# Eight node batches instead of seven in a two-layer graph kernel: last batch of four tiles, second-layer chains in two pieces

**Profiler page.** How to read it: one execution, slowest core, us unless ns; L and a number is a source line. 1 busy time by engine, 2 the same in 40 slices (tenths; PEclk the granted TensorE clock), 3 DMA queues, 4 the chain that set the end, 5 groups by cost and what they waited for, 6 DMA issues and landing times.

```text
span 2095.6 us, 61236 instructions
## 1 busy us (share of the span) xinstructions
PE 1578.9 (75%) x22006; PEld 1266.9 (60%) x22006; DVE 1285.3 (61%) x3584; ACT 858.4 (41%) x2162; POOL 1496.0 (71%) x1589
## 2 busy tenths in 40 slices
PE   4777677776776667777777787778778878988886
PEld 3555455555555556555655666667666766777775
DVE  8876555756557565576555675565765556566244
ACT  4554343444435344344433443443543434444111
POOL 6777777777777777777777777777777777777510
PEclk8888788888789888898888998999888989999888
DMA  5544443434335454454444444554444444554891
GB/s 130 153 145 146 144 138 95 137 125 133 115 102 150 146 155 127 147 158 140 119 139 135 137 134 147 147 151 116 132 131 133 134 123 126 172 166 152 308 336 30
DMA packets 190197, 301.54 MB, mean 144 GB/s; under 512 B 65654, under 2 KB 121899, under 8 KB 183759
## 3 DMA queue, kind: packets, MB, share of 16 engines
q1 hardware_dynamic: 93832, 168.05, 22.5%
q0 software_dynamic: 50112, 51.41, 12.6%
q10 hardware_dynamic: 45959, 78.20, 12.2%
HBM read 188.19 MB, written 109.32 MB: 142 GB/s over the span
## 4 chain that ended last, share of the span: by engine, by line
POOL 55%; issue 24%; PE 12%; DMA 4%; DVE 2%; ACT 1%; ACTq 1%; POOLq 1%; DVEq 0%; SPq 0%
POOL gathered_rows L733 55%; DMA gathered_rows<-in_x,idx 3%; PE sums_ps L1178 1%; PE node_ps L1154 1%; PE types_ps L1154 1%; PE sums_ps L1154 1%; PE coefs_ps L1277 1%; PE sums_ps L1255 1%; PE coefs_ps L1244 1%; PE dense_ps L1154 1%; PE sums_ps L1191 1%; PE sums_ps L1307 1%; DMA x_table<-x_nodes 1%; PE dense_ps L1277 0%; ACT acc_room L874 0%
## 5 line engine op out<-in xcount | busy, mean ns | idle before, releaser
L733 POOL DMA_INDIRECT gathered_rows<-in_x,idx x1559 | 1476.3, 947 | 481.2 <-issue 468.2
L1178 PE MATMUL sums_ps<-gathered_rows,chunk_factors 128*32 128x64 f32 x3118 | 141.4, 256 | 381.6 <-issue 191.0
L1763 DVE TENSOR_TENSOR first_room<-first_room,dve_ps 128x1024 bf16<-128x1024 bf16 x585 | 365.3, 680 | 0.0
L1178 PEld LDWEIGHTS sums_ps<-gathered_rows,chunk_factors 128*32 128x32 f32 x3118 | 78.4, 124 | 404.0 <-issue 194.7
L953 ACT COPY room<-dense_ps 128x294 f32 x390 | 169.0, 433 | 314.1 <-PE dense_ps L1154 263.0
L953 ACT COPY room<-node_ps 128x294 f32 x390 | 168.9, 433 | 269.9 <-PE node_ps L1154 156.2
L1757 DVE TENSOR_TENSOR first_room<-dve_ps,first_room 128x1960 bf16<-128x1960 f16 (+2 forms) x260 | 238.8, 939 | 0.0
L1154 PE MATMUL dense_ps<-first_room 128*128 128x245 bf16 x1170 | 216.2, 298 | 27.1 <-DVE first_room L1763 27.1
L1154 PE MATMUL sums_ps<-first_room 128*128 128x245 bf16 (+1 forms) x1170 | 234.0, 312 | 0.0
L1785 DVE TENSOR_TENSOR dve_ps<-coefs_ps,edges 128x32 f32<-128x32 f32 x196 | 38.9, 198 | 307.1 <-PE coefs_ps L1139 301.6
L1842 DVE TENSOR_TENSOR acc_room<-acc_room,sums_ps 128x88 f32 x196 | 47.9, 245 | 291.3 <-PE sums_ps L1191 275.3
(11 more groups left out here) (313 smaller groups left out, 2572.8 us busy)
## 6 DMA issues: line engine op xcount, KB each, us to landing
acc_room<-block_table ACTq DMA_DIRECT2D x189, 374.5 KB
block_table<-room SPq DMA_DIRECT2D x11, 2621.5 KB
type_rows<-in_edge_type SPq DMA_DIRECT2D x260, 96.0 KB
gathered_rows<-in_x,idx POOLq DMA_INDIRECT x1559
block_table<-room SPq DMA_DIRECT2D x9, 2247.0 KB
block_table<-room SPq DMA_DIRECT2D x9, 1872.5 KB
first_room<-block_table SPq DMA_DIRECT2D x42, 374.5 KB, 6.8
block_table<-room SPq DMA_DIRECT2D x10, 1498.0 KB
```

What stands on the lines that cost most here:

```text
L733: pool.indirect_dma_start(gathered_rows[:, s, j, 0:D], None, rows, bass.IndirectOffsetOnAxis(ap=idx[:, s, j:j + 1], axis=0)).then_inc(rows ...
L1178: last = nc.tensor.matmul(parts_ps[lane:lane + LANE, D * k:D * k + D], chunk_factors[:, q, c, :], rows, start=True, stop=True)
L1763: last = nc.vector.tensor_tensor(lo_hot[:, w, q0:q1, :, :], lo_hot[:, 2, q0:q1, :, :], part_of_weights(w), ALU.mult)
```

**Starting point.**

| | us |
|---|---|
| median of three runs | 2099.34 |
| lowest, highest | 2098.63, 2105.05 |
| profiled execution, its own time | 2097.98 |
| its span, first to last instruction | 2095.6 |
| busy in the span: PE, PEld | 1578.9, 1266.9 |
| busy: DVE, ACT, POOL | 1285.3, 858.4, 1496.0 |

**Computes.**

```python
def _L0_gnn_ref(h, weight, w_comp, bias, edge_norm, src, dst, etype):
    coeff = w_comp[etype]                                # 32 edge types, 4 bases
    msg_b = jnp.einsum('ei,bio->ebo', h[src], weight)
    msg = jnp.einsum('ebo,eb->eo', msg_b, coeff) * edge_norm[:, None]
    return jax.nn.relu(jax.ops.segment_sum(msg, dst, num_segments=N) + bias)

def _L1_gnn_ref(x, edge_index, edge_weight, W, b):       # with a loop of weight 1 at each node
    norm = deg_inv[dst] * ew
    return jax.ops.segment_sum(norm[:, None] * (x @ W)[src], dst, num_segments=N) + b

x = _layernorm(x + _L0_gnn_ref(x, ..., src, dst, edge_type_32))
x = _layernorm(x + _L1_gnn_ref(x, edge_index, edge_weight, L1_gnn_W, L1_gnn_b))
```

**Change tried.**

- **Batches.** Seven of 7 tiles become eight of 7, 7, 7, 7, 7, 6, 4 and 4 tiles (`BATCH_TILES`). Everything that ran over `b * BATCH` runs over `FIRST_TILE[b]`. Batches are turned at iterations 11, 20, 29, 39, 48, 56 and 61 (57 was the sixth and last).
- **Plan.** The quotas become 3, 2, 2 units a step from iteration 50, and 3, 3, 3 from iteration 58 on. From `AHEAD_FROM` on, units of newly entered blocks come ahead of the waiting ones. Units in the loop rise from 189 (1,323 tiles) to 208 (1,385 tiles). Late units rise from 80 (560 tiles, 19 partial sums) to 121 (484 tiles, 6 partial sums), all of four tiles; `LEFT_OVER` has 54, `REST` still 67. Of the late ones 12 and 2 (6 and 1) come before the last sums of gathered rows.
- **Slots.** A late slot holds 5 tiles (`LATE_SLOT`, 535 words). SyncE issues the first nine late loads (219.1 KB each) ahead of the last block's store, into the half of `room` that block 63 has left. Early slots are 6, of which the sixth is open only once batch 6 is turned (`FREED_BY`), so five serve iterations 58 to 62, where six did from 59.
- **Chains.** `take_y` no longer takes statistics. `begin_norm_of_y` does that with `begin_norm` and stands one unit behind. `OVER_AT` is 32 (20), so the gathered sums stand behind the 33rd unit of `REST`. The transforms stand after units 35, 39, 43, 47, 51, 57 and 64.

```diff
-BATCH = 7
-BATCHES = TILES // BATCH
+BATCH_TILES = (7, 7, 7, 7, 7, 6, 4, 4)
+BATCHES = len(BATCH_TILES)
+FIRST_TILE = [sum(BATCH_TILES[:b]) for b in range(BATCHES + 1)]
...
-TURNED_AT = (11, 20, 29, 39, 48, 57)
+TURNED_AT = (11, 20, 29, 39, 48, 56, 61)
...
-QUOTA = {1: (1, 1, 1), 2: (1, 1, 1), 3: (2, 1, 2), 4: (2, 1, 2), 5: (3, 2, 3)}
+QUOTA = {1: (1, 1, 1), 2: (1, 1, 1), 3: (2, 1, 2), 4: (3, 2, 2), 5: (3, 3, 3), 6: (3, 3, 3)}
+AHEAD_FROM = 5
+FREED_BY = [min(b for b in range(BATCHES) if FIRST_TILE[b + 1] * P >= (v + 1) * SLOT) for v in range(EARLY_SLOTS)]
...
-LATE_FIRST = 6
-LATE_SECOND = 7
+SLOTS = 28
+LATE_FIRST = 12
+LATE_SECOND = 14
 TURN_AT = REST_AT
 COMPLETES = [max(n for n, (b, _, _) in enumerate(REST) if b < at) for at in TURNED_AT]
-OVER_AT = 20
-TRANSFORM_AFTER = [max(n + 2, OVER_AT + 3 * b + 3) for b, n in enumerate(COMPLETES)]
+OVER_AT = 32
+TRANSFORM_AFTER = [max(n + 2, OVER_AT + 4 * b + 3) for b, n in enumerate(COMPLETES)]
 TAKE_AFTER = [n + 2 for n in TRANSFORM_AFTER]
-NORM_AFTER = [n + 4 for n in TRANSFORM_AFTER]
+BEGIN_AFTER = [min(n + 1, len(REST) - 1) for n in TAKE_AFTER]
+NORM_AFTER = [min(n + 3, len(REST) - 1) for n in TAKE_AFTER]
...
+                    if i == ITERS - 1:
+                        for u in range(LATE_AT, LATE_AT + n_room_slots):
+                            load_unit(sp, u)
                     store_block(i, i)
...
-                nc.vector.tensor_tensor(h_nodes[:, ts, :], h_nodes[:, ts, :], y_room, ALU.add).then_inc(h_step, 1)
+                nc.vector.tensor_tensor(h_nodes[:, ts, :], h_nodes[:, ts, :], y_room[:, 0:n, :], ALU.add).then_inc(h_step, 1)
+
+            def begin_norm_of_y(b):
+
                 dve.wait_ge(h_step, b + 1)
                 take_stats(1, b)
+                begin_norm(1, b)
...
                     if n in TAKE_AFTER:
                         b = TAKE_AFTER.index(n)
                         take_y(b, y_ps[b % 2])
-                        begin_norm(1, b)
+                    if n in BEGIN_AFTER:
+                        begin_norm_of_y(BEGIN_AFTER.index(n))
                     if n in NORM_AFTER:
                         end_norm(1, NORM_AFTER.index(n))
```

More of the change, by code:

```diff
@@ L95, with batches_done @@
 REGISTERS = 16
+def batches_done(b):
+    return sum(at <= b for at in TURNED_AT)
 def tiles_done(b):
-    return BATCH * sum(at <= b for at in TURNED_AT)
+    return FIRST_TILE[batches_done(b)]
 def first_hots():
@@ L123, in plan_visits @@
         if last and i == TURNED_AT[last] + 2:
-            for b in apart(range(OPEN[last])):
-                entered = last == 1 or b >= OPEN[last - 1]
-                first = tiles_done(b) // BATCH if entered else last
-                waiting += [(b, k, entered and k == first and first > 0) for k in range(first, last + 1)]
+            seen = 0 if last == 1 else OPEN[last - 1]
+            of_entered = [(b, k, k == batches_done(b) > 0) for b in apart(range(seen, OPEN[last])) for k in range(batches_done(b), last + 1)]
+            of_seen = [(b, last, False) for b in apart(range(seen))]
+            waiting = of_entered + waiting + of_seen if last >= AHEAD_FROM else waiting + of_seen + of_entered
         for s in range(U):
```

156 lines of the change are left out of this document (82 added, 74 removed).

**Estimate beforehand.** GpSimd's indirect transfers were taken to bound the loop, VectorE the chains; summed tail terms ended the span at 2078.9 instead of 2095.6, 16.7 us off, giving a median of 2083 (0.8% faster), 8-in-10 range 2074 to 2094.

**After the run.** The edit saved 0.52% of the run time.

| | before | after |
|---|---|---|
| median, us (five runs each) | 2099.39 | 2089.16 |
| lowest, highest | 2098.63, 2105.05 | 2087.99, 2091.63 |
| profiled execution: own time, span | 2097.98, 2095.6 | 2089.16, 2087.3 |

The ratio is 0.9948, with a 95% interval from 0.9935 to 0.9961. The change brings 0.5%, where the prediction said 0.8% (2083). It lies inside the range and on the right side, but a third of the gain is missing. In the spans, which the sum was made of, 8.3 us were gained instead of 16.7.

The account below looks back on a forecast made before the run.

Parts of the forecast that it names:

- 40 left-over units and the turning, to `REST`: Behind the last batch's transform: 11 units at 1.2 GHz, 11.1 us; 29 at VectorE's pace, 13.3 us; turning 0.5 us.
- 33 units of `REST`: Units ahead of the gathered sums, 0.46 us each at VectorE's pace (range 0.42 to 0.55): 15.2 us.
- four periods of seven tiles: Second-layer chains: VectorE is the bound, `take_y` starts 7.0 us apart, up to the fifth at 2049.4.
- the period before the six-tile chain: Second-layer chains, from the fifth `take_y`: 3.93 + 1.30 + six additions and a load (2.2) = 7.4 us.
- last chain and store: End of the kernel: last chain of four tiles 5.2 us, then 3.3 us for the store, ending at 2078.9.
- I take the loop at nothing: GpSimd hides it: First-layer loop: added TensorE work fits its spare 2.75 us in 30; cost 0, range -2 to +3 us.
- VectorE busy or loading registers without a gap: Expected sign in the chains: VectorE without a gap from 2021 to 2075 us, TensorE idle half of it.
- 1, TensorE as the bound at 1.2 GHz: Chains: low clock makes a period 7.1 us on TensorE, worst case 2089 us; chance 0.12.
- 2, the loop falls behind: Loop, iterations 58 to 62: unit loads land late and lag adds up, 2108 at 2.5 us late; chance 0.07.
- 3, the loads bound the tail: Tail: small loads cost 0.96 us each as before, lasting to 2024; 2093 to 2094 us, no change; chance 0.09.
- 4, not seen: Gathered sums: GpSimd's rows still land behind unit 33; 9 us later needed for 1 us loss; no chance of its own.
- The Trainium skill's rule against small loads: Late loads: transfers of 1 MiB and more advised; its fit gives 2.5 us per small load, 112 loads 280 us.

Follow-up runs that it names:

- e1: Changed kernel with VectorE's bias addition for the last batch issued one iteration earlier; 2085.14 us, ratio 0.9930 to the kernel before.
- e2: Changed kernel with GpSimd's eight `preset` additions issued behind its last gathers instead of ahead; 2085.04 us, ratio 0.9933 to the kernel before.
- e4: Changed kernel with ScalarE's unit loads spread within a step, one behind each chunk copy; 2078.94 us, ratio 0.9904 to the kernel before.
- e6: e5_both with VectorE's second-layer chains in one piece, statistics directly behind `take_y`; 2080.04 us, ratio 0.9912 to the kernel before.
- e12_shared: e5_both with 30 left-over units moved among REST's of the same four blocks, so one register load serves eight; 2073.73 us, ratio 0.9873.
- e5_both: Changed kernel with both the earlier bias addition of e1 and the spread loads of e4; 2079.91 us, ratio 0.9910 to the kernel before.
- e9_seven: e5_both with seven batches of seven tiles and their unit plan, as in the kernel before; 2080.73 us, ratio 0.9907 to the kernel before.
- e10_before_over32: Kernel before with only the gathered sums moved behind unit 33 of REST and transforms four units apart; 2084.30 us, ratio 0.9928.
- e8_over20: e5_both with the gathered sums back behind unit 21 of REST, transforms following accordingly; 2088.03 us, ratio 0.9950 to the kernel before.

**Why the prediction was right in sign and half wrong in size.**

| step of the sum | forecast, us | after, us | difference |
|---|---|---|---|
| last transform of layer one begins | 1971.35 | 1979.88 | +8.5 |
| it takes | 3.6 | 2.0 | -1.6 |
| 40 left-over units and the turning, to `REST` | 24.9 | 22.3 | -2.6 |
| 33 units of `REST` | 15.2 | 16.9 | +1.7 |
| gathered sums | 3.6 | 3.6 | 0 |
| to the first `take_y` | 2.8 | 3.7 | +0.9 |
| four periods of seven tiles | 28.0 | 27.7 | -0.3 |
| the period before the six-tile chain | 7.4 | 9.1 | +1.7 |
| the next two | 13.6 | 13.3 | -0.3 |
| last chain and store | 8.5 | 8.7 | +0.2 |
| end of the span | 2078.9 | 2087.3 | +8.4 |

**The step that failed is "I take the loop at nothing: GpSimd hides it" and, with it, "cost 0, in a range of -2 to +3 us".** All of the missing 8.4 us lies there. Behind that point the sum of 107.6 us is right to 0.2. The term's own range ended at +3 and it measured +8.5; that the whole stayed inside 2074 to 2094 is due to the width that other terms gave the range, not to this one. I had counted TensorE's room (2.75 us in 30) and not ScalarE's, which issues the loads of the units in the loop: ten transfers at 0.33 to 0.47 us in one step. The lag of some 4 us (1961.21 for 1957.23), of which they are the greater part, was half of it. It pushed VectorE's bias addition behind GpSimd's additions, a second cost that the prediction didn't have at all. e1 and e2 show the second, e4 both. With both gone the transform begins at 1970.18 and the span is 2079.4, near the forecast of 2078.9. That agreement is in part luck: this profiled execution is the slowest of e4_spread's four, and its median, 2078.94, is 3.8 us better than the 2082.7 that the sum gave.

**Behind it, errors cancel.** TensorE's clock was back at 1975.39 (0.56 us a unit, 0.98 at 1970.34), ahead of the last transform; TensorE had been at work on units from 1970.34 on. Up to `REST` it was low again from 1982 to 1985 only. I had it low to 1986. That is -4.2 us in two rows. `REST` took 0.51 us a unit instead of 0.46, in the stated 0.42 to 0.55: the groups of four are 1.86 us apart, 0.465 a unit, but once TensorE stood 1.17 us within a unit for nothing that the profile shows.

**The chains: right.** `take_y` starts 6.9 us apart for 7.0, the cut changes nothing that the medians show (e6), and the last chains fit to 0.3 us. "VectorE busy or loading registers without a gap" was not quite so: in the period before the six-tile chain TensorE stood 2.49 us and then transformed for 2.83 us at 1.2 GHz, while VectorE waited.

**The waits.** TensorE waits for no gathered rows in `REST`, as forecast, and nowhere for `unit_loaded`.

**The rivals.** 1, TensorE as the bound at 1.2 GHz: the clock did fall, but cost only the 1.7 us of that one period. 2, the loop falls behind: it did, yet by another mechanism than a load that lands late, and by 4 us and not 25; this is the rival that I should have worked out on every engine. Its own sum doesn't come out either: 29 us less two is 27 and not 25, and the time equals the kernel before at about 1.9 us late and not 2.3. 3, the loads bound the tail: no, 219.1 KB at 387 GB/s (2006 to 2020) are 0.57 us a load, and e12_shared runs at 0.405 us a unit without a wait, on the lead of the slots. 4, not seen. The Trainium skill's rule against small loads ("DMA: Bandwidth & Descriptors"), given no weight, was close to having none: queued loads of 219.1 KB moved 387 GB/s, 89% of the 436 by which the page reckons. Its fit and its table are for transfers issued by GpSimd, which I hadn't said; these come from SyncE. A small effect is there: from 2006 to 2020, with the DMA engines full, the small loads of e5_both moved 383 GB/s and the large ones of e9_seven 406, and TensorE waited for neither.

**What I did not ask** is which part brings the gain. The sum was made in the new order and never split. e10_before_over32 gets 15 us with two lines, e9_seven shows the batches at nothing once those lines are in, and e8_over20 why the place of the sums matters.

**What to carry to other kernels.**

When a change adds work in a loop that another engine bounds, count the room of every engine for the worst single step, issues of transfers included; a delay of one engine can bring two instructions of others side by side that must not be. Where producer and consumer are joined by four banks, try long work of the consumer every four units, with the producer's own long work behind them. Split a bundled change into its parts before trusting the sum: here two lines alone gave as much as the whole, and the gains of the parts overlapped.

**What the runs showed of the hardware that I had not expected.**

- A VectorE addition with both inputs in SBUF stood still while GpSimd ran six additions from SBUF one behind the other: 6.17 us for 0.42. It was let in only at the end of the sixth of seven.
- A load of VectorE's registers for the units held up the additions by 0.22 us a value, whether two, four or eight came at once (0.48, 0.92, 1.80).
- In the chains, from 2034 to 2050 us, TensorE's granted clock was 1.00 in e9_seven (seven tiles a unit, busy 11.62 of 16 us), 0.50 in e5_both (four tiles) and 0.79 in e10_before_over32 (seven), though it stands for part of each period in all. What keeps it up was not tried.
- A transfer that ScalarE issued took its queue 0.33 to 0.47 us in the row of ten (one in the kernel before took 1.63), and the ten held a bank, and so TensorE, for 4.2 us.
